# Mixture-of-experts tail of a vision block: the waits for up and down weights are parted, high halves move to ScalarE, and results are put between low halves

**Profiler page.** How to read it: one execution, slowest core, us unless ns; L and a number is a source line. 1 busy time by engine, 2 the same in 40 slices (tenths; PEclk the granted TensorE clock), 3 DMA queues, 4 the chain that set the end, 5 groups by cost and what they waited for, 6 DMA issues and landing times.

```text
span 355.5 us, 9564 instructions
## 1 busy us (share of the span) xinstructions
PE 317.0 (89%) x3358; PEld 267.7 (75%) x3358; DVE 232.7 (65%) x527; ACT 173.1 (49%) x379; POOL 155.8 (44%) x224
## 2 busy tenths in 40 slices
PE   3789899999998899999999999599999999999950
PEld 2568788877777798899998777378888777777730
DVE  0236578889888776679979789916555565554540
ACT  1136557877777575746685665523233332323210
POOL 0416557667764434301171444524453544434231
PEclk9989999999999999999999999979999999999996
DMA  7461234437300100581689785311323323243121
GB/s 260 134 210 40 97 102 155 130 126 253 103 15 25 34 28 28 165 273 16 146 235 287 227 215 153 61 30 31 63 34 58 48 45 61 31 61 43 20 31 15
DMA packets 18323, 36.35 MB, mean 102 GB/s; under 512 B 3269, under 2 KB 10920, under 8 KB 18280
## 3 DMA queue, kind: packets, MB, share of 16 engines
q1 hardware_dynamic: 11848, 27.71, 24.2%
q0 software_dynamic: 6432, 8.03, 14.9%
HBM read 28.52 MB, written 7.21 MB: 101 GB/s over the span
## 4 chain that ended last, share of the span: by engine, by line
PE 64%; DVE 13%; DMA 7%; ACT 6%; issue 5%; POOL 2%; SPq 0%; DVEq 0%; ACTq 0%; POOLq 0%
PE bank L740 17%; PE bank L753 11%; PE bank L458 9%; PE bank L548 5%; PE bank L755 5%; PE bank L585 5%; PE bank L483 5%; DVE weights L1228 4%; DMA out_rows<-y,add_id 2%; DMA slot_rows<-x_rows,gather_id 2%; DMA out_rows<-y 2%; PE bank L537 1%; DMA weights<-in_w_embed 1%; PE bank L491 1%; PE bank L415 1%
## 5 line engine op out<-in xcount | busy, mean ns | idle before, releaser
L740 PEld LDWEIGHTS bank<-x_t,weights 128*128 x1200 | 84.8, 99 | 31.2 <-issue 6.2
L740 PE MATMUL bank<-x_t,weights 128*128 128x128 f16 x1200 | 100.7, 221 | 4.8 <-DVE weights L1228 4.8
L890 ACT ACTIVATE act_out<-bank 128x512 f32<-128x512 f32 (+2 forms) x72 | 42.3, 587 | 99.1 <-PE bank L740 85.4
L753 PE MATMUL bank<-weights,hid_hi 128*128 x200 | 76.9, 386 | 0.1
L1100 POOL DMA_INDIRECT out_rows<-y,add_id x26 | 42.9, 1648 | 75.0 <-DVE y L1406 57.2
L1220 DVE TENSOR_SCALAR hid_hi<-act_out 128x512 f16<-128x512 f32 x52 | 22.3, 428 | 51.3 <-ACT act_out L890 51.2
L755 PE MATMUL bank<-weights,hid_lo 128*128 x200 | 55.0, 275 | 0.0
L1222 DVE SCALAR_TENSOR_TENSOR hid_lo<-act_out,hid_hi 128x512 f16<-128x512 f32 (+2 forms) x72 | 48.7, 681 | 3.9 <-ACT hid_hi L901 1.9
L1228 DVE SCALAR_TENSOR_TENSOR weights<-stage,weights 128x1024 f16<-128x1024 f32 x36 | 42.7, 1222 | 0.0
L458 PE MATMUL bank<-weights 128*111 128x256 f32 x132 | 33.9, 413 | 7.3 <-DMA weights<-in_w_embed 5.7
L854 ACT ACTIVATE weights<-stage 128x1024 f16<-128x1024 f32 x36 | 36.3, 1050 | 0.0
(11 more groups left out here) (137 smaller groups left out, 525.2 us busy)
## 6 DMA issues: line engine op xcount, KB each, us to landing
stage<-in_w_ffn SPq DMA_DIRECT2D x36, 512.0 KB, 5.7
weights<-in_patches SPq DMA_DIRECT2D x11, 333.0 KB, 2.9
x_rows<-rows SPq DMA_DIRECT2D x11, 111.0 KB
out_rows<-weights SPq DMA_DIRECT2D x10, 111.0 KB
out_rows<-y POOLq DMA_DIRECT2D x9, 119.0 KB, 5.1
weights<-in_w_embed SPq DMA_DIRECT2D x1, 768.0 KB, 4.5
weights<-in_w_qk SPq DMA_DIRECT2D x1, 512.0 KB, 6.1
slot_rows<-x_rows,gather_id POOLq DMA_INDIRECT x26, 3.5
```

What stands on the lines that cost most here:

```text
L740: mm = nc.tensor.matmul(o, weights[:, bass.ds(base + 2 * k * CHUNK + 2 * (col - col % D) + w * D + col % D, P)], x_t[:, b, (2 * x + k) * P ...
L753: nc.tensor.matmul(bank[5 + b][0:m, :], hid_hi[:, b, c * P:c * P + m], weights[:, bass.ds(at, 2 * D)], start=(c == 0), stop=False)
L890: nc.scalar.activation(d_, s_, ACT.Silu, scale=1.0 / (X_SCALE * W_SCALE)).then_inc(hid_acted, 1)
```

**Old kernel.**

- measured, median of 3 (range): 359.95 us (358.25 to 360.14)
- profiled execution, its own time: 357.51 us
- its span in the trace: 355.5 us
- TensorE matmuls busy: 317.0 us, 89%
- VectorE / ScalarE / GpSimd busy: 232.7 / 173.1 / 155.8 us
- chain that ended last: PE 64%, DVE 13%, DMA 7%, ACT 6%, issue 5%
- high half of hidden values on VectorE (L1220), 52 times: 428 ns each
- low half of hidden values on VectorE (L1222), 72 times: 681 ns each
- low half of a weight chunk on VectorE (L1228), 36 times: 1222 ns each
- high half of a weight chunk on ScalarE (L854), 36 times: 1050 ns each

**Reference program.**

```python
x_flat = layernorm(h).reshape(T, D)                      # T = 1184, D = 256
shared = silu(x_flat @ shared_w1.T) @ shared_w2.T         # hidden 1024
gates = softmax(top_k(x_flat @ gate_w.T, 2))              # 2 of 8 experts a token
h_e = einsum('td,ehd->teh', x_flat, experts_w1)           # every expert
expert_out = einsum('teh,edh->ted', silu(h_e), experts_w2)
selected = einsum('ted,te->td', expert_out, gates)        # gate 0 for the rest
out = h + shared + selected
```

**Modification.** A slot's up products now wait for the up weights of the experts it may use, and the down products of the slot before wait for theirs. ScalarE writes the high halves of the hidden values in slots 0 to 7. The up chunks of slot 0 are interleaved with the down chunks of the last shared unit. From slot 8 VectorE puts the scaling of the result between the two low halves, and the last slot's down product is formed in one half bank, so that its result is one instruction. The diff below has the code of TensorE first, then of ScalarE (from silu_half on), then of VectorE.

```diff
+UP_CHUNKS = 2
+ACT_HI = 8
...
-            def down(n, b, m, base):
+            def last_down(n, b, base):
                 for c in range(HC):
                     if c % 4 == 0:
                         pe.wait_ge(lo_ready, 2 * n + c // 4 + 1)
                     at = base + 2 * KC * CHUNK + c * 2 * D
-                    nc.tensor.matmul(bank[5 + b][0:m, :], hid_hi[:, b, c * P:c * P + m],
-                                     weights[:, bass.ds(at, 2 * D)], start=(c == 0), stop=False)
-                    mm = nc.tensor.matmul(bank[5 + b][0:m, 0:D], hid_lo[:, b, c * P:c * P + m],
-                                          weights[:, bass.ds(at, D)], start=False, stop=(c == HC - 1))
+                    for hid, w in ((hid_hi, 0), (hid_hi, 1), (hid_lo, 0)):
+                        mm = nc.tensor.matmul(bank[5 + b][:, 0:D], hid[:, b, c * P:(c + 1) * P],
+                                              weights[:, bass.ds(at + w * D, D)],
+                                              start=(c == 0 and hid is hid_hi and w == 0),
+                                              stop=(c == HC - 1 and hid is hid_lo))
...
-            wait_split(pe, 2 * CHUNKS)
-            slot_up(0, base_of[0])
-            rows_of(1)
-            shared_down(UNITS - 1, 0)
-            shared_down(UNITS - 1, 1)
-            pe.wait_ge(y_scaled, UNITS - 1)
...
+            def first_slot():
+                wait_split(pe, CHUNKS + UP_CHUNKS)
+                n = UNITS
+                pe.wait_ge(x_t_ready, 1)
+                for c in range(HC):
+                    up_chunk(n, 0, P, base_of[0], c)
+                    if c == 5:
+                        rows_of(1)
+                    if c % 4 == 0:
+                        pe.wait_ge(lo_ready, 2 * (UNITS - 1) + c // 4 + 1)
+                    if c == 0:
+                        pe.wait_ge(y_scaled, UNITS - 2)
+                    shared_chunk(UNITS - 1, c)
+                pe.wait_ge(y_scaled, UNITS - 1)
...
             def slot_step(j):
                 this_expert, last_expert = base_of[j], base_of[j - 1]
                 if j < EXPERTS:
-                    wait_split(pe, (j + 2) * CHUNKS)
+                    wait_split(pe, (j + 1) * CHUNKS + UP_CHUNKS)
...
+                    if c == 0 and j <= EXPERTS:
+                        wait_split(pe, (j + 1) * CHUNKS)
                     down_chunk(n - 1, 1 - b, P, last_expert, c)
...
             for j in range(SLOT_TILES - 1):
                 silu_half(UNITS + j, P, 0)
+                if j < ACT_HI:
+                    hidden_hi(UNITS + j, 0)
                 copy_x_t(j + 1)
                 silu_half(UNITS + j, P, 1)
+                if j < ACT_HI:
+                    hidden_hi(UNITS + j, 1)
                 late_hi(UNITS + j)
...
-                if n >= UNITS:
+                if n >= UNITS + ACT_HI:
                     nc.vector.tensor_scalar(four(hid_hi), src, H_SCALE, None, ALU.mult).then_inc(hi_ready, 1)
...
+            def last_y(j):
+                n = UNITS + j
+                dve.wait_ge(y_ready, n + 1)
+                nc.vector.tensor_scalar(y[:, j % 2], bank[5 + j % 2][:, 0:D], slot_gate[:, j:j + 1], None,
+                                        ALU.mult).then_inc(y_scaled, 1)
...
             for j in range(SLOT_TILES - 1):
-                for half_ in range(2):
-                    split_hidden(UNITS + j, j % 2, P, half_)
+                split_hidden(UNITS + j, j % 2, P, 0)
                 if j == 0:
                     shared_y(UNITS - 1)
-                else:
-                    if j == 1:
-                        late_lo(UNITS + j)
-                        for q in range(3):
-                            dve.wait_ge(shared_out[q], 16 * len(range(q, UNITS, 3)))
+                elif j >= ACT_HI:
+                    dve.wait_ge(added, 16 * (j - 2))
+                    slot_y(j - 1)
+                split_hidden(UNITS + j, j % 2, P, 1)
+                if j == 1:
+                    late_lo(UNITS + j)
+                    for q in range(3):
+                        dve.wait_ge(shared_out[q], 16 * len(range(q, UNITS, 3)))
+                if 1 <= j < ACT_HI:
                     if j >= 3:
                         dve.wait_ge(added, 16 * (j - 2))
                     slot_y(j - 1)
                 if j != 1:
                     late_lo(UNITS + j)
             j = SLOT_TILES - 1
+            split_hidden(UNITS + j, j % 2, P, 0)
             dve.wait_ge(added, 16 * (j - 2))
             slot_y(j - 1)
-            for half_ in range(2):
-                split_hidden(UNITS + j, j % 2, P, half_)
+            split_hidden(UNITS + j, j % 2, P, 1)
             dve.wait_ge(added, 16 * (SLOT_TILES - 2))
-            slot_y(SLOT_TILES - 1)
+            last_y(SLOT_TILES - 1)
```

More of the change, by code:

```diff
@@ L568, in shared_down @@
             def shared_down(n, half_):
-                m = tokens_of(n)
                 pe.wait_ge(lo_ready, 2 * n + half_ + 1)
@@ L582, in shared_down, with shared_chunk @@
                 for c in range(4 * half_, 4 * half_ + 4):
[L583 to L589, removed]
+                    shared_chunk(n, c)
+            def shared_chunk(n, c):
+                m = tokens_of(n)
+                at = 2 * KC * CHUNK + c * 2 * D
+                for hid, w in ((hid_hi, 0), (hid_hi, 1), (hid_lo, 0)):
+                    mm = nc.tensor.matmul(bank[down_bank(n)][0:m, 0:D], hid[:, n % 2, c * P:c * P + m],
+                                          weights[:, at + w * D:at + (w + 1) * D],
+                                          start=(c == 0 and hid is hid_hi and w == 0),
+                                          stop=(c == HC - 1 and hid is hid_lo))
+                if c == HC - 1:
                     mm.then_inc(y_ready, 1)
@@ L642, in inverse @@
                 mm.then_inc(inverse_ready, 1)
-            def slot_up(j, base):
-                pe.wait_ge(x_t_ready, j + 1)
-                for half_ in range(2):
-                    up_half(UNITS + j, half_, P, base, lambda q: x_t[:, j % 2, q * P:(q + 1) * P])
-            def down(n, b, m, base):
+            def last_down(n, b, base):
                 for c in range(HC):
@@ L783, in last_slot @@
                         down_chunk(n - 1, 1 - b, P, last_expert, 2 * c + 1)
+            first_slot()
             for j in range(1, SLOT_TILES - 1):
@@ L787, in _ @@
             last_slot(SLOT_TILES - 1)
-            down(UNITS + SLOT_TILES - 1, (SLOT_TILES - 1) % 2, P, base_of[SLOT_TILES - 1])
+            last_down(UNITS + SLOT_TILES - 1, (SLOT_TILES - 1) % 2, base_of[SLOT_TILES - 1])
         @block.scalar
@@ L891, in silu_half, with hidden_hi @@
                                      scale=1.0 / (X_SCALE * W_SCALE)).then_inc(hid_acted, 1)
-            def shared_hi(n, half_):
-                m = tokens_of(n)
+            def hidden_hi(n, half_):
+                m = tokens_of(n) if n < UNITS else P
                 act.wait_ge(hid_acted, 2 * n + half_ + 1)
@@ L960, in _ @@
             copy_prob_t(NT - 1)
-            shared_hi(0, 0)
+            hidden_hi(0, 0)
             copy_x2_t(NT - 4)
-            shared_hi(0, 1)
+            hidden_hi(0, 1)
             copy_attn_t(NT - 2)
@@ L967, in _ @@
             copy_attn_t(NT - 1)
-            shared_hi(1, 0)
+            hidden_hi(1, 0)
             shared_silu(1, 1)
-            shared_hi(1, 1)
+            hidden_hi(1, 1)
             copy_x2_t(NT - 3)
@@ L974, in _ @@
             shared_silu(2, 0)
-            shared_hi(2, 0)
+            hidden_hi(2, 0)
             norm2(NT - 1)
@@ L978, in _ @@
             shared_silu(2, 1)
-            shared_hi(2, 1)
+            hidden_hi(2, 1)
             tanh_gap(NT - 3)
@@ L982, in _ @@
             shared_silu(3, 0)
-            shared_hi(3, 0)
+            hidden_hi(3, 0)
             tanh_gap(NT - 2)
             shared_silu(3, 1)
-            shared_hi(3, 1)
+            hidden_hi(3, 1)
             for n in range(4, UNITS):
@@ L989, in _ @@
                     shared_silu(n, half_)
-                    shared_hi(n, half_)
+                    hidden_hi(n, half_)
                 if n == 4:
```

**Estimate beforehand.** TensorE was taken to bound the kernel; 7.15 us for the wait and its clock plus 0.9 us at the end made 8.05 us, from 359.95 to 351.9. Predicted: 351.8 us, range 349.8 to 354.6.

**Outcome.** Faster: a run takes 2.4% less time than it did.

The changed kernel takes 350.13 us (median of 4 runs, 348.98 to 351.09) against 359.1 us of the kernel before in the same comparison (356.86 to 360.14). The ratio is 0.9763, interval 0.9726 to 0.9800: about 8.5 us less, 7.2 to 9.8.

A forecast was written before the change was run, and what follows sets the result against it.

The forecast's parts named there:

- The wait and its clock: Before slot 7: TensorE's whole 4.8 us wait for weights goes, and 2.35 us of slow clock come back, 7.15 us together.
- slots at the old pace: Slots other than those around the wait: the sum had no term for a change in their pace.
- No gap but one: Over the 26 slots TensorE works without a gap except for one wait, 4.8 us before slot 7.
- The end: Chain of adds into DRAM: starts 1.1 us earlier, the next result may cost 0.2 us; 0.9 us taken.
- Slot 0 and ScalarE: Slot 0's mixing was given nothing; high halves on ScalarE free 0.86 us of VectorE a slot, with no term in the sum.
- The way to slower: ScalarE's extra halves delay weight splits and x_t copy by 1.25 us in eight slots, 10 us: 362 us; slower, chance 0.02.

**Why the prediction was right, and where it was not.**

**Main cause.** The gain comes from letting a slot's up products start before its down weights are split. With only the old wait put back, the changed kernel took 356.28 us instead of 350.13; with only the waits parted, the old kernel took 352.63 us instead of 358.3. By their ratios to the kernel before, each is worth 6.2 us of the 8.5 us by which the change is faster.

The stretches below are measured from one group of transposes of gathered rows to another; each slot has one group, and slots are numbered from 0.

**The wait and its clock: right.** The prediction took 4.8 us of wait and 2.35 us of slow clock behind it, 7.15 us, because the 34 chunks that slot 7's up products need were split at 225.59 us, before TensorE stopped at 226.5. The traces give 7.06 us (slot 7 to slot 8 took 12.89 us before and 5.83 after), and 7.59 us when the wait was put back into the new kernel. That 7.06 is so close to 7.15 is in part luck: another trace of the old wait, with only the order at the end changed, has 11.86 us instead of 12.89. That the clock fell for idleness is shown: with 40 spare matmuls in the wait the granted clock stayed at 1.00, the 2.4 GHz level, instead of 0.80 and then 0.50, the 1.2 GHz level, and the kernel took 356.05 us instead of 358.3. The Trainium skill, "TensorE: Matmul & The Clock Gate", section "What's actually happening", says that "the default state is throttled, and activity releases the throttle". This pair of traces agrees.

**The step that failed: slots at the old pace.** The sum left the other slots as they were. In truth 1.0 us of the 7.15 was given back. Behind the wait the old kernel ran seven slots 5.50 us apart before it fell to 5.65; the changed kernel, which has no such wait, runs at some 5.65 from the start, so from slot 8 to slot 25 it takes 96.04 us against 95.02. The old kernel with spare matmuls in the wait took 95.96 us there: the idle time and the slow clock behind it had paid for the fast slots, not the weights. What takes the 0.15 us is TensorE's own queue: with the numbers of the experts from slot 9 on left out, and with them the addresses made from them, these slots came 5.50 us apart and the kernel took 347.3 us. The queue took its lead in the 4.7 us behind the wait, where the granted clock was 0.50 and the queue's own instructions were as fast as at 1.00: ahead of the wait it loaded a slot's number 0.15 us before that slot's transposes, behind the slow clock 1.45 us before them, and seven slots later 0.13 us, just as the pace fell. In the changed kernel and in the one with spare matmuls it was 0.16 and 0.14 us. During the wait the queue stood still too. The Trainium skill, "Perfetto Trace Analysis", section "Tensor Engine Instruction (MATMUL, LD_WEIGHTS)", says that the sequencer can fetch the next instruction once it has pushed one into the wait queue. The lead of 1.45 us agrees with that.

**No gap but one: not quite.** The prediction said that TensorE works without a gap over the slots except for the wait for weights. In the old kernel it also waited 0.4 us for gathered rows.

**The end: right in kind, a little too large.** The prediction took 0.9 us for the chain of adds into DRAM, 1.1 us earlier at its start less 0.2 us for the next result. Its start, the third add from the end, moved by 1.29 us (from 5.50 to 4.21 us behind the last group of transposes). But the next result now comes behind the high and low half of slot 25, so its add had to wait for VectorE and 0.6 us were lost, not 0.2. From the last group to the end it is 23.78 us before and 23.12 after, 0.66 us; the old kernel with only the new order at the end showed 0.6 us in its trace and 0.4% (0.04 to 0.71%) in its times, 356.83 us instead of 358.3.

**Slot 0 and ScalarE: taken as nothing, worth about 0.6 us.** From slot 0 to slot 7 it took 40.24 us before and 39.61 after, 0.63 us less. With the high halves back on VectorE in the changed kernel it took 40.04 us, TensorE waited 0.7 us for low halves, and the kernel took 351.05 us. So 0.43 us of the 0.63 go with the high halves on ScalarE and 0.20 with the rest. In both kernels the 0.4 us wait for gathered rows is gone. That gather starts only when the last shared result has been added into DRAM, and the change scales that result 7.35 us behind slot 0's group instead of 8.81. The wait was absent in one other run of the old order too, so its end is not a matter of this change alone.

**The way to slower did not come.** ScalarE, with two more halves a slot, was to delay the weight splits and the copy of x_t. The last weight splits started 0.2 to 0.3 us later, and TensorE waited for neither.

**The total.** 8.05 us were forecast and 8.5 measured. In the traces the errors nearly offset each other, which is luck: 1.0 us too much for the slots' pace, 0.2 too much at the end, 0.1 too much for the wait, 0.6 too little in slots 0 to 7, together 7.3 us. The rest lies in which executions were profiled: the one before took 357.51 us where the median is 359.1, the one after 350.72 where it is 350.13. What makes the executions of one kernel differ is not shown in full. One source of such differences is seen in the traces: the slow clock behind the same 4.8 us wait cost 1.0 us less in one trace of the old wait than in another.

**What to carry to other kernels.**

A wait for several pieces should be cut to what its first user needs. Compare the time at which the smaller count was reached with the time at which the engine stopped: here 0.9 us of margin (0.7 us in the trace of the changed kernel) decided that the whole wait went. Add to an idle stretch the slow clock behind it, and take away what the engine's queue gains while the clock is slow; to know the second, look whether the same loop runs faster right behind the stretch than later. In loops with addresses known only on the chip, that queue work can be the next limit: here it set the pace of the late slots, once the lead was used up.

**What was not expected of the hardware.**

- An idle stretch with the slow clock behind it made the following slots faster: 5.50 us against 5.65 to 5.67 us for the same matmuls at the same granted clock of 1.00, for seven slots. TensorE's queue had come 1.45 us ahead while the matmuls ran at a granted clock of 0.50, and used this up. With spare matmuls in the idle time, and so no slow clock, the effect was gone.
- Loading a number and making addresses on TensorE's queue costs 0.15 us a slot of 5.65 us although TensorE is shown as 100% busy; without them the kernel is 2.8 us faster (347.3 against 350.13 us). The busy share hides it: the ends of matmuls are modelled in the profile.
- The same 4.8 us wait cost different amounts of clock: granted 0.80 and 0.50 in the wait and in the 4.7 us behind it in one trace, 0.94 and 0.70 in another, 1.0 us apart.
